# A four-stage graph network kernel: semaphores cleared once, edge counts made in two other stages, layer norms by block

## The chip, the cores and the metric

The kernel runs on one core of a Trainium2 chip. The metric is the time of one execution on the device in microseconds (us), the median of three runs. A core has a matrix engine (TensorE, PE in the rows; PEld is its loading of weights), a vector engine (VectorE, DVE), an engine for activations (ScalarE, ACT), GpSimd (POOL) and SyncE (SP), which here only issues DMAs and, between stages, clears semaphores. The five run on their own and wait for one another by semaphores. TensorE's granted clock is 1.00 at 2.4 GHz and 0.50 at 1.2 GHz.

## What is computed

A graph of 1024 nodes with 512 features and 17408 directed edges goes through four graph layers. Each is followed by a residual sum and a layer norm (the last layer has the same form, only its inner work differs):

```python
edge_index = jnp.stack([src, dst])
x = _layernorm(x + _L0_gnn_ref(x, edge_weight, W_gcn, b_gcn, W_mlp, b_mlp, edge_index))   # graph convolution, 2 layers
x = _layernorm(x + _L1_gnn_ref(x, edge_index, Ws, Wb, a_w, a_b))                         # attention, 8 heads
x = _layernorm(x + _L2_gnn_ref(x, edge_attr_4, edge_attr_32, edge_index, ...))           # interaction over edges
x = _layernorm(x + _L3_gnn_ref(x, wc, wn, bias, edge_index))                             # graph conv

def _layernorm(x, axis=-1, eps=1e-05):
    m = jnp.mean(x, axis=axis, keepdims=True)
    v = jnp.var(x, axis=axis, keepdims=True)
    return (x - m) / jnp.sqrt(v + eps)

def _L3_gnn_ref(x, wc, wn, bias, edge_index):          # cut
    sums = segment_sum(beta[dst], src)
    counts = segment_sum(ones, src)                    # number of edges of a node
    return alpha + sums / counts[:, None] + bias
```

The last layer divides by the number of edges of each node; these numbers are the edge counts of this document.

## The kernel before

`build_program` (L1873) runs the stages one after the other. Each stage is one or more blocks of five instruction streams, one for each engine, and a block ends when all five have reached its end. The node features stay in SBUF as eight blocks of 128 nodes, `c.x`. `NB` is 8, `FB` is 4.

- Order the edges (`order_edges`), then `build_adjacency`: one-hot products add up `c.pair`, which holds for each pair of node blocks a 128x128 tile of summed weights (`adjacency`) and one of numbers of edges (`counts`). From here on the numbers of edges don't change.
- `gcn`, the graph convolution. Its last loop goes over eight blocks: TensorE multiplies (L757), VectorE scales, adds to `c.x` and takes statistics (L822 to L832, `measure`). Behind the loop stands the layer norm.
- `gat`, attention, in two blocks: one prepares scores, the other runs over 64 tiles (8 node blocks by 8 heads). For each tile ScalarE and VectorE make the probabilities, TensorE transposes them (L1032) and multiplies (L1043). Every eight tiles VectorE divides the heads, adds them to `c.x` and takes statistics (`take_heads`, L1083 to L1090). Behind the loop stands the layer norm.
- `interaction` in three blocks: `interaction_nodes`, the node stage, transposes the nodes, loads weights (SyncE, L1183 to L1196) and makes tables; `interaction_edges` goes over the edges; `interaction_out` makes the result and the layer norm.
- `graph_conv`, the last layer, with a layer norm of its own.

In the node stage TensorE's order is: transposes (L1235, L1238), 64 products of a `counts` tile with a column of ones (L1242, each runs as two instructions), then, behind waits for the transposes' copies, the loads (`all_loaded`) and the copied counts (`numbers_out`), two products for `p0` (L1250) and the products of the gates (L1257, L1259). ScalarE copies the transposes, then the counts into `c.numbers` (L1306), waits for the loads, makes `p0` (L1310), and takes a root (L1313) as soon as VectorE has the squares (L1349 to L1353). SyncE stores the rows of the tiles (L1201), then waits for the near rows and stores the tables (L1206, L1209).

`layer_norm` (L537) gives three pieces. `measure` takes the statistics of one block. `scale`, on VectorE, waits for all of them, aggregates the eight blocks (L559), adds epsilon (L562), waits for ScalarE's root (L553), takes the reciprocal (L564) and scales eight blocks of 128x512 (L566). `root` is ScalarE's only share.

`semaphore` (L56) takes a semaphore and notes it in `c.used`. `clear_semaphores` (L62) is a block of its own in which SyncE clears all that were noted, one instruction for each; then they are given back. It stands between stages at five places: behind `order_edges`, `build_adjacency`, `gcn`, `gat` and `interaction`. The border between the two blocks of `gat` and those within `interaction` have none.

## Time and profile before

| | us |
|---|---|
| median of three runs | 1544.84 |
| lowest and highest run | 1543.94, 1546.96 |
| span of the profiled execution | 1540.5 |
| TensorE, VectorE, ScalarE, GpSimd busy | 1389.5, 1134.6, 779.7, 711.1 |

The span goes from the first to the last instruction of one execution that the profiler recorded; the rows below all come from it. The difference to the median, 4.3 us, is what lies around the span and what one run differs from another. A row of the timeline gives the start, the time, the engine, the line, the operation, what is written and read, and in brackets for how long the engine had been idle and what ended that. "PEq" in a bracket stands for the end of a block, which all engines wait for.

### The profile page before, as it was taken

What the parts mean: (1) busy time and instruction counts of PE and PEld (TensorE: products, weight loads), DVE (VectorE), ACT (ScalarE), POOL (GpSimd) and SP (SyncE); (2) the same over time, 40 slices, a digit from 0 to 9 for tenths busy, and PEclk for the clock granted to TensorE, in tenths of its full rate; (3) what the DMA queues carried; (4) which work ended last, traced back from release to release, by engine and by line L of the source; (5) the groups of instructions that cost most, each with busy time, mean ns of one, the idle gap of its engine ahead of it and who ended that gap; (6) DMA issues with size and microseconds to landing.
All of it is one profiled execution on the core that took longest, in us unless ns stands there. A gap on an engine that the chain in (4) does not pass through costs nothing. (4 is left out here: it accounts for less than half of the span.)

```text
span 1540.5 us, 22563 instructions
## 1 busy us (share of the span) xinstructions
PE 1389.5 (90%) x6840; PEld 827.7 (54%) x6850; DVE 1134.6 (74%) x2016; ACT 779.7 (51%) x1997; POOL 711.1 (46%) x752
## 2 busy tenths in 40 slices
PE   5589899899997989999787699999999999985998
PEld 3245587644443568999784444444444444433443
DVE  8976588771307379999725599999999999996023
ACT  2155355300000269888614288787878788861100
POOL 0000299537760056000004588888888888840000
PEclk9889999999998889898858899999999999997999
DMA  8992000100000302300011544445444544401001
GB/s 234 57 171 92 1 1 1 46 9 16 15 15 0 110 11 42 49 1 1 1 37 41 188 155 150 143 145 154 146 141 151 153 144 142 150 25 45 18 14 41
DMA packets 96901, 117.82 MB, mean 76 GB/s; under 512 B 50057, under 2 KB 78153, under 8 KB 96785
## 3 DMA queue, kind: packets, MB, share of 16 engines
q1 hardware_dynamic: 80433, 44.83, 15.8%
q0 software_dynamic: 16352, 71.55, 15.0%
q8 instruction: 60, 0.98, 0.3%
q14 instruction: 56, 0.46, 0.1%
HBM read 96.02 MB, written 11.55 MB: 70 GB/s over the span
## 5 line engine op out<-in xcount | busy, mean ns | idle before, releaser
L637 POOL DMA_INDIRECT records<-recs,place_i x136 | 143.2, 1053 | 134.0 <-POOLq L871 55.3
L431 POOL TENSOR_SCALAR hot_i<-iota_row,il 128x128 f32<-128x128 bf16 x125 | 108.0, 881 | 179.1 <-DVE il L453 172.2
L1437 POOL DMA_INDIRECT far<-far_rows,far_node x150 | 167.3, 1115 | 44.4 <-issue 24.5
L1043 PE MATMUL sum_ps<-wx,early_weights 128*128 128x65 f32 x1024 | 138.1, 294 | 12.2 <-DVE early_weights L1075 12.2
L1043 PEld LDWEIGHTS sum_ps<-wx,early_weights 128*128 128x128 f32 x1024 | 135.9, 214 | 13.8 <-DVE early_weights L1075 13.8
L1585 ACT ACTIVATE far<-far,recs 128x128 f32<-128x128 f32 x450 | 138.6, 386 | 0.0
L367 PE MATMUL perm_ps<-hot_high,hot_low 128*128 128x400 f32 x272 | 97.4, 522 | 21.3 <-ACT hot_high L237 21.3
L747 PE MATMUL gcn_ps<-pair,hs 128*128 128x512 f32 x256 | 112.0, 600 | 3.2 <-DVE hs L815 3.2
L1482 PE MATMUL near_ps<-near_parts,hot_t 128*128 x450 | 88.1, 333 | 10.7 <-DVE hot_t L1614 10.6
L1574 ACT ACTIVATE pair<-f_ps,recs 128x256 f32<-128x256 f32 x150 | 72.1, 481 | 50.5 <-PE s_ps L1518 50.5
L530 PE MATMUL built_ps<-hot_i,hot_j 128*128 128x256 f32 x400 | 94.4, 379 | 0.0
L1644 DVE TENSOR_TENSOR pair<-pair,s_ps 128x1024 f32<-128x1024 f32 x75 | 90.6, 1208 | 0.0
L822 DVE SCALAR_TENSOR_TENSOR h<-gcn_out_ps,root_p,bias_gcn 128x512 f32<-128x512 f32 x16 | 12.0, 751 | 104.4 <-PE gcn_out_ps L757 104.4
L445 ACT ACTIVATE hot_i<-hot_i,w_sorted 128x128 f32<-128x128 f32 x200 | 61.1, 388 | 54.6 <-DVE hot_i L476 54.6
L367 PEld LDWEIGHTS perm_ps<-hot_high,hot_low 128*128 128x128 f32 x272 | 53.9, 199 | 64.4 <-DVE hot_low L310 22.5
L1518 PE MATMUL f_ps<-w,soft 32*128 32x512 f32 x300 | 84.5, 640 | 3.6 <-DVE soft L1636 3.6
L1518 PE MATMUL s_ps<-w,soft 32*128 32x512 f32 x300 | 84.5, 640 | 0.0
L747 PEld LDWEIGHTS gcn_ps<-pair,hs 128*128 128x128 f32 x256 | 49.2, 192 | 65.1 <-issue 61.1
L530 PEld LDWEIGHTS built_ps<-hot_i,hot_j 128*128 128x128 f32 x400 | 75.8, 189 | 15.1
L1032 PE MATMUL turn_ps<-ident,prob 128*128 128x128 f32 x512 | 77.3, 301 | 7.0 <-ACT prob L1005 6.8
L1063 DVE SCALAR_TENSOR_TENSOR z<-s_all,t_j,z 128x1024 f32<-128x1024 f32 x64 | 82.0, 1281 | 1.7 <-ACT z L998 1.7
L237 ACT ACTIVATE hot_high<-hot_high,ratio 128x200 f32<-128x200 f32 x136 | 51.7, 451 | 61.5 <-DVE hot_high L314 61.5
(337 smaller groups left out, 3254.2 us busy)
## 6 DMA issues: line engine op xcount, KB each, us to landing
pair<-zeros SPq DMA_DIRECT2D x1, 8576.0 KB
places<-local_rows SPq DMA_DIRECT2D x75, 64.0 KB, 3.8
s_all<-s_rows SPq DMA_DIRECT2D x8, 512.0 KB, 8.2
records<-empty_record SPq DMA_DIRECT2D x1, 2925.0 KB, 63.0
far<-far_rows,far_node POOLq DMA_INDIRECT x150, 4.7
recs<-in_edge_attr SPq DMA_DIRECT2D x1, 2176.0 KB, 26.7
records<-recs,place_i POOLq DMA_INDIRECT x136, 2.2
w_gcn<-in_L_gnn_W_gcn SPq DMA_DIRECT2D x2, 1024.0 KB, 7.7
```

Source lines behind the costliest of these rows:

```text
L367: last = nc.tensor.matmul(perm_ps[:], hot_low[:, g % HR, k, :], hot_high[:, g % HR, k, :, :], start=False, stop=False)
L431: nc.gpsimd.tensor_scalar(hot_i[:, g % 2, k, 1, :], c.iota_row[:], il[:, t + k:t + k + 1], None, ALU.is_equal).then_inc(hot_i_ready, 1)
L530: nc.tensor.matmul(out, hot_j[:, g % 2, k, :], hot_i[:, g % 2, k, :, :], start=False, stop=False)
L637: c.nc.gpsimd.indirect_dma_start(c.rows[:, :], bass.IndirectOffsetOnAxis(ap=c.place_i[:, t:t + 1], axis=0), c.recs[:, t, :], None).then_in ...
L747: last = nc.tensor.matmul(ps[u % 4][:], hs[:, b, f * P:f * P + P], adjacency(c, b, half * FB, FB), start=(b == 0), stop=(b == NB - 1))
L1043: last = nc.tensor.matmul(sum_ps[b % 2][:, h // 4, at:at + DH + 1], prob_t[:, n % PS, k, :], wx[:, k, h, :], start=(k == 0), stop=(k == NB ...
L1063: nc.vector.scalar_tensor_tensor(z[:, n % ZS, :], s_all[:, h, :], t_j[:, h, b:b + 1], z[:, n % ZS, :], ALU.add, ALU.max).then_inc(leaked, 1)
L1437: nc.gpsimd.indirect_dma_start(far[:, u % UNROLL, k, :], None, c.far[:, :], bass.IndirectOffsetOnAxis(ap=far_node[:, t:t + 1], axis=0)) \
L1482: last = nc.tensor.matmul(near_ps[:, k, 0:3 * MUL], hot_t[:, u % 3, k * P:k * P + P], c.near[:, bass.ds(block_of, 1), n, P1_AT:X_AT], star ...
L1518: last = nc.tensor.matmul(to, soft[rows, :], c.w_2[rows, :], start=True, stop=True)
L1585: last = nc.scalar.activation(far[:, r, k, m * MUL:(m + 1) * MUL], far[:, r, k, (4 + m) * MUL:(5 + m) * MUL], ACT.Copy, scale=c.recs[:, u ...
L1644: nc.vector.tensor_tensor(weight[:, b, :, :, :], weight[:, b, :, :, :], s_ps[:].rearrange("p k (a v) -> p k a v", a=4), ALU.mult).then_inc ...
```

## The change

Five edits, in this order in the diff:

- `clear_semaphores` and its five calls are gone. `finish_stages` notes the semaphores of all stages up to attention ahead of the node stage, and `clear_finished` clears them on SyncE within the node stage, between the stores of the tile rows and the wait for the near rows. Those of the later stages are not cleared. Three semaphores for loaded inputs are noted now as well.
- `count_edges` makes the products of the edge counts. At the end of `gcn` TensorE makes the first four columns into `ps[0]`, at the end of the second block of `gat` the other four into `turn_ps[0]`; ScalarE copies them into `c.numbers` behind its share of the norm. The 64 products, their copy and the wait for it leave the node stage.
- `measure` aggregates the block before it (`settle`), so `scale` has one aggregation left.
- A new small instruction makes `centre`, which is the mean times minus the reciprocal root.
- VectorE scales five blocks, ScalarE the other three (`BY_SCALAR`), as an identity with scale and bias.

The norm of `graph_conv` is not touched.

```diff
-def clear_semaphores(c):
-
-    with c.nc.Block() as block:
-        @block.sync
-        def _(sp):
-            for one in c.used:
-                sp.sem_clear(one)
-    c.semaphores.close()
-    c.used = []
+def finish_stages(c):
+
+    c.finished, c.finished_stack = c.used, c.semaphores
+    c.used, c.semaphores = [], ExitStack()
+
+
+def clear_finished(c, sp):
+
+    for one in c.finished:
+        sp.sem_clear(one)
...
+def count_edges(c, blocks, to, ready):
+
+    for b in blocks:
+        for k in range(NB):
+            last = c.nc.tensor.matmul(to[:, b:b + 1], counts(c, k, b), c.ones[:, 0:1], start=(k == 0),
+                                      stop=(k == NB - 1))
+    last.then_inc(ready, 1)
...
+BY_SCALAR = 3
...
-    def measure(b, y):
+    def measure(dve, b, y):
         nc.vector.bn_stats(stats[:, b, :], y).then_inc(measured, 1)
-
-    def root(act):
-
-        act.wait_ge(variance_ready, 2)
+        if b:
+            settle(dve, b - 1)
+
+    def settle(dve, b):
+
+        dve.wait_ge(measured, b + 1)
+        nc.vector.bn_aggr(moments[:, b, :], stats[:, b, :]).then_inc(settled, 1)
+
+    def root(act, y, out):
+
+        act.wait_ge(variance_ready, 1)
         nc.scalar.activation(spread[:], spread[:], ACT.Sqrt).then_inc(root_ready, 1)
-
-    def scale(dve, chain, y, out):
-
-        dve.wait_ge(measured, NB)
-        for b in range(NB):
-            last = nc.vector.bn_aggr(moments[:, b, :], stats[:, b, :])
-        last.then_inc(variance_ready, 1)
-        dve.wait_ge(variance_ready, 1)
+        act.wait_ge(centre_ready, 1)
+        for b in range(NB - BY_SCALAR, NB):
+            nc.scalar.activation(out(b), y(b), ACT.Identity, bias=centre[:, b:b + 1], scale=spread[:, b:b + 1]) \
+                .then_inc(scaled, 1)
+
+    def scale(dve, y, out):
+
+        settle(dve, NB - 1)
+        dve.wait_ge(settled, NB)
         nc.vector.tensor_scalar(spread[:], moments[:, :, 1], EPS, None, ALU.add).then_inc(variance_ready, 1)
         dve.wait_ge(root_ready, 1)
-        chain(nc.vector.reciprocal(spread[:], spread[:]))
-        for b in range(NB):
-            last = nc.vector.tensor_scalar(out(b), y(b), moments[:, b, 0:1], spread[:, b:b + 1],
-                                           ALU.subtract, ALU.mult)
-        chain(last)
+        nc.vector.reciprocal(spread[:], spread[:]).then_inc(shrink_ready, 1)
+        dve.wait_ge(shrink_ready, 1)
+        nc.vector.scalar_tensor_tensor(centre[:], moments[:, :, 0], -1.0, spread[:], ALU.mult, ALU.mult) \
+            .then_inc(centre_ready, 1)
+        for b in range(NB - BY_SCALAR):
+            nc.vector.tensor_scalar(out(b), y(b), moments[:, b, 0:1], spread[:, b:b + 1], ALU.subtract, ALU.mult) \
+                .then_inc(scaled, 1)
+        dve.wait_ge(scaled, NB)
...
@@ gcn, TensorE behind its last product, and ScalarE behind its last copy @@
+                count_edges(c, range(FB), ps[0], numbers_ready)
-                root(act)
+                root(act, lambda b: c.x[:, b, :], lambda b: c.x[:, b, :])
+                act.wait_ge(numbers_ready, 1)
+                nc.scalar.copy(c.numbers[:, 0:FB], ps[0][:, 0:FB])
...
@@ gat, second block: ScalarE and TensorE behind the last tile @@
-                root(act)
+                root(act, lambda b: c.x[:, b, :], lambda b: c.x[:, b, :])
+                act.wait_ge(numbers_ready, 1)
+                nc.scalar.copy(c.numbers[:, FB:NB], turn_ps[0][:, 0, FB:NB])
                 add_up(TILES - 1)
+                count_edges(c, range(FB, NB), turn_ps[0][:, 0, :], numbers_ready)
...
@@ interaction, and interaction_nodes on SyncE, TensorE and ScalarE @@
+        finish_stages(c)
         interaction_nodes(c)
+        c.finished_stack.close()
...
+            clear_finished(c, sp)
             rows = c.far.rearrange("(b p) r -> p b r", p=P)
             sp.wait_ge(near_out, NB)
...
-            for b in range(NB):
-                for k in range(NB):
-                    last = nc.tensor.matmul(ps[5][:, b:b + 1], counts(c, k, b), c.ones[:, 0:1], start=(k == 0),
-                                            stop=(k == NB - 1))
-            last.then_inc(numbers_ready, 1)
             pe.wait_ge(turned_out, NB)
             pe.wait_ge(loaded, all_loaded)
-            pe.wait_ge(numbers_out, 1)
...
-            act.wait_ge(numbers_ready, 1)
-            nc.scalar.copy(c.numbers[:], ps[5][:, 0:NB]).then_inc(numbers_out, 1)
             act.wait_ge(loaded, all_loaded)
...
@@ build_program: the five calls @@
-                clear_semaphores(c)
```

## Rows read from the trace of the kernel before

**Rows 1.** Page, part 1: busy us, share of the span, instructions.

```profile
PE 1389.5 (90%) x6840; PEld 827.7 (54%) x6850; DVE 1134.6 (74%) x2016; ACT 779.7 (51%) x1997; POOL 711.1 (46%) x752
```

**Rows 2.** Timeline, VectorE's first instruction behind five borders, and behind one without clearing.

```profile
175.66 0.27 DVE L451 TENSOR_SCALAR il_i<-code_i 128x200 int32<-128x200 int32 x1 [2.29 <-PEq L64]
...
299.92 0.06 DVE L790 MEMSET one_gcn<- 128x1 f32 x1 [1.39 <-PEq L64]
...
495.54 0.72 DVE L935 TENSOR_SCALAR pair<-pair 128x1024 f32<-128x1024 f32 x1 [1.85 <-PEq L64]
...
774.53 0.43 DVE L1339 SCALAR_TENSOR_TENSOR i_local<-block_of_sup,recs 128x150 f32<-128x150 f32 x1 [2.83 <-PEq L64]
...
1418.68 1.68 DVE L1842 TENSOR_SCALAR counted_rows<-x_sb,numbers 128x512 f32<-128x512 f32 x4 [4.46 <-PEq L64]
...
1387.86 4.91 DVE L1709 TENSOR_TENSOR pair<-pair,own_rows 128x512 f32<-128x512 f32 x8 [0.32 <-PEq L1399]
```

**Rows 3.** Timeline of the node stage.

```profile
781.50 25.03 PE L1242 MATMUL node_ps<-ones,pair 128*128 128x1 f32 x128
...
784.92 0.85 SPq L1201 DMA_DIRECT2D local_rows<-tile_rows  x2
787.82 0.17 DVE L1344 TENSOR_SCALAR b_g_neg<-b_g 128x2 f32<-128x2 f32 x1 [12.86 <-DMA w_f<-in_L_gnn_W_f]
...
793.18 1.23 DVE L1353 TENSOR_TENSOR length<-length,pair 128x1024 f32<-128x1024 f32 x1
806.57 0.17 ACT L1306 COPY numbers<-node_ps 128x8 f32<-128x8 f32 x1 [24.21 <-PE node_ps L1242]
...
806.88 3.75 PE L1250 MATMUL node_ps<-x_t,w_pre 128*128 128x512 f32 x4 [0.35 <-ACT numbers L1306]
...
811.26 1.04 ACT L1313 ACTIVATE length<-length 128x1024 f32<-128x1024 f32 x1
...
812.35 1.13 PE L1257 MATMUL node_ps<-x_t,w_g 128*128 128x512 f32 x2 [1.72 <-ACT length L1313]
...
833.70 0.39 SPq L1206 DMA_DIRECT2D far_rows<-near_rows  x1
```

**Rows 4.** Timeline at the two ends, and one aggregation of the last layer.

```profile
485.62 0.75 DVE L822 SCALAR_TENSOR_TENSOR h<-gcn_out_ps,root_p,bias_gcn 128x512 f32<-128x512 f32 x1 [0.50 <-PE gcn_out_ps L757]
...
488.58 0.64 DVE L559 BATCH_NORM_AGGREGATE moments_gcn<-stats_gcn 128x2 f32<-128x6 f32 x8
...
489.94 3.74 DVE L566 TENSOR_SCALAR x_sb<-x_sb,moments_gcn,spread_gcn 128x512 f32<-128x512 f32 x8
...
760.26 3.68 PE L1043 MATMUL sum_ps<-wx,early_weights 128*128 128x65 f32 x32
...
767.96 3.74 DVE L566 TENSOR_SCALAR x_sb<-x_sb,moments_gat,spread_gat 128x512 f32<-128x512 f32 x8
...
1495.52 0.18 DVE L1862 BATCH_NORM_AGGREGATE moments_conv<-stats_conv 128x2 f32<-128x6 f32 x1
```

**Rows 5.** Windows: length, busy us (instructions) by engine, PEclk, DMA share, GB/s.

```profile
600.00:700.00 100.00, 93.07 (x743) 92.13 (x741) 93.71 (x121) 87.02 (x86) 5.52 (x5) 0.88 0.22 32
```

**Rows 6.** Windows at the two ends and over the edge counts, same columns.

```profile
485.60:490.40 4.80, 0.00 (x0) 0.00 (x0) 4.30 (x15) 0.21 (x1) 0.00 (x0) 1.00 0.00 0
490.50:495.40 4.90, 0.00 (x0) 0.00 (x0) 3.18 (x7) 0.00 (x0) 0.00 (x0) 0.50 0.00 0
763.95:766.90 2.95, 0.00 (x0) 0.00 (x0) 2.75 (x10) 0.00 (x0) 0.00 (x0) 1.00 0.00 0
767.00:774.40 7.40, 0.00 (x0) 0.00 (x0) 4.35 (x14) 0.21 (x1) 0.00 (x0) 0.50 0.00 0
...
784.00:806.00 22.00, 22.00 (x106) 22.00 (x105) 6.41 (x7) 0.00 (x0) 0.00 (x0) 0.50 0.04 8
```

**Rows 7.** Waits of VectorE in attention's loop: us in total, times, longest.

```profile
DVE early_weights L1075 <- PE turn_ps L1032: 12.9, 5, 4.0
```

More of the change, by code:

```diff
@@ L543, in layer_norm @@
     spread = sbuf(c, f"spread_{name}", [P, NB], F32, stack)
-    measured, variance_ready, root_ready = (
-        semaphore(c, f"{what}_{name}") for what in ("blocks_measured", "variance_ready", "roots_ready"))
-    def measure(b, y):
-        nc.vector.bn_stats(stats[:, b, :], y).then_inc(measured, 1)
-    def root(act):
-        act.wait_ge(variance_ready, 2)
-        nc.scalar.activation(spread[:], spread[:], ACT.Sqrt).then_inc(root_ready, 1)
-    def scale(dve, chain, y, out):
-        dve.wait_ge(measured, NB)
-        for b in range(NB):
-            last = nc.vector.bn_aggr(moments[:, b, :], stats[:, b, :])
-        last.then_inc(variance_ready, 1)
-        dve.wait_ge(variance_ready, 1)
+    centre = sbuf(c, f"centre_{name}", [P, NB], F32, stack)
@@ new lines, in layer_norm @@
+    measured, settled, variance_ready, root_ready, shrink_ready, centre_ready, scaled = (
+        semaphore(c, f"{what}_{name}") for what in (
+            "blocks_measured", "blocks_settled", "variance_ready", "roots_ready", "shrink_ready", "centres_ready",
+            "blocks_scaled"))
+    def measure(dve, b, y):
+        nc.vector.bn_stats(stats[:, b, :], y).then_inc(measured, 1)
+        if b:
[3 more added lines that the diff above has]
+        nc.vector.bn_aggr(moments[:, b, :], stats[:, b, :]).then_inc(settled, 1)
@@ L608, in gcn_inputs @@
     c.w_sorted = sbuf(c, "w_sorted", [P, T2], F32, stack)
[L609 to L610 removed]
+    c.first_in = semaphore(c, "first_weights_loaded")
+    c.gcn_in = semaphore(c, "gcn_inputs_loaded")
 def load_gcn_weights(c, sp, l, loaded):
@@ L832, in _ @@
                             chain(nc.vector.tensor_tensor(c.x[:, b, :], c.x[:, b, :], h[:, b % 4, :], ALU.add))
-                            measure(b, c.x[:, b, :])
-                scale(dve, chain, lambda b: c.x[:, b, :], lambda b: c.x[:, b, :])
+                            measure(dve, b, c.x[:, b, :])
+                scale(dve, lambda b: c.x[:, b, :], lambda b: c.x[:, b, :])
 def gat(c):
@@ L1100, in _ @@
                 take_heads(NB - 1)
-                scale(dve, chain, lambda b: c.x[:, b, :], lambda b: c.x[:, b, :])
+                scale(dve, lambda b: c.x[:, b, :], lambda b: c.x[:, b, :])
 HID = 32
@@ L1150, in interaction_nodes @@
     f1_cleared, first_part, rest_step = (semaphore(c, "node_" + n) for n in ("f1_cleared", "first_part", "rest_step"))
-    numbers_ready, numbers_out = (semaphore(c, "node_" + n) for n in ("numbers_ready", "numbers_out"))
     places_turned, places_out, places_made = (semaphore(c, "places_" + n) for n in ("turned", "out", "made"))
@@ L1720, in _ @@
                                                      ALU.mult, ALU.add))
-                measure(b, c.x[:, b, :])
-            scale(dve, chain, lambda b: c.x[:, b, :], lambda b: c.x[:, b, :])
+                measure(dve, b, c.x[:, b, :])
+            scale(dve, lambda b: c.x[:, b, :], lambda b: c.x[:, b, :])
         @block.scalar
@@ L1729, in _ @@
                     .then_inc(turned_out, 1)
-            root(act)
+            root(act, lambda b: c.x[:, b, :], lambda b: c.x[:, b, :])
         @block.tensor
```

12 lines of the change are left out of this document (4 added, 8 removed).

## The prediction

> **What bounds the kernel now.** I read the busy table of the page first, then the timeline at each border between stages, then the whole timeline of the node stage, and last the granted clock in short windows around the places that receive the edge counts. The busy table [rows 1] has TensorE at 90% of the 1540.5 us, but that is an average over stages with different limits, so it prices none of this change. What counts is who is late at the places the change touches, and these are four.
>
> First, the five borders that clear semaphores. VectorE's idle time there is put down to the end of a block [rows 2]: 2.29, 1.39, 1.85, 2.83 and 4.46 us, 12.82 us together, in which no engine works. The border without a clearing takes 0.32 us [rows 2]. Second, the node stage [rows 3]: TensorE makes the edge counts for 25.03 us, from 781.50 to 806.53, and everything else waits behind them: ScalarE's copy of the counts, then the first products at 806.88, then the root at 811.26. The other conditions of that root are long met: VectorE has the squares ready at 794.41 (793.18 + 1.23). Third, the ends of graph convolution and attention [rows 4]: TensorE is done at 485.6 and at 763.94, and VectorE alone works on to 493.68 and 771.70. Fourth, the attention loop, where VectorE is busy 93.71 of 100 us and TensorE 93.07 [rows 5]: an instruction added to VectorE there lies on the path.
>
> **The change part by part.**
>
> *Semaphores.* By the code the five clearings handle 26, 10, 19, 36 and 64 semaphores, 155 in all. The idle times of rows 2 lie on a line over these counts: (4.46 - 1.39) / (64 - 10) = 0.057 us for one, and 0.82 us for none, which is a second block's border and the usual one. Without clearing blocks each border should take 0.32 us. Saved: 12.82 - 5 x 0.32 = 11.2 us. What is moved: the clearings of the first four stages, now 104 (155 - 64, plus 4 + 4 of the longer norms, 2 of the counts, 3 inputs' semaphores), come on SyncE's queue behind the stores of the tile rows, which end at 785.77, and ahead of the wait for the near rows [rows 3]. They take 104 x 0.057 = 5.9 us, to 791.7. Queued behind them are the stores of the far rows, at 833.70 before and some 16 us earlier afterwards, so about 25 us of cover remain; if that were gone, the edge stage would start up to 5.9 us later. The last stages' semaphores are cleared nowhere; that costs nothing within the span. A side effect at the first border: TensorE idles 1.9 us less before the bias products, which may spare it a stretch at 1.2 GHz. I take 0, and up to 1.8 us of gain as the other end, by what the far end of the node stage's four products loses at half clock (3.75 us for four, [rows 3], half of it).
>
> *Counts out of the node stage.* Without them the first products wait for the loads, whose last one lets VectorE start at 787.82 [rows 3]. They then take 3.75 us at the same 1.2 GHz as before, ScalarE's two outputs end about 792.4, and the squares of 794.41 are now the last to come. The root moves from 811.26 to 794.44: 16.8 us. What can take some of it back is the clock: before, the first gate products came 1.7 us after those four and ran at full speed; now they come some 4 us after. If they start at half speed, the first exponential waits for four instructions at 0.94 us (3.75 / 4, [rows 3]) in place of half that, so 1.9 us are lost; the products behind it hide behind VectorE's chain. I take the middle, a saving of 15.9 us, between 14.9 and 16.8.
>
> *Counts into the two ends.* Each end gets 32 of the 64 products, 64 of 128 instructions. What they cost depends on the clock. In the node stage, 784 to 806 us, 105 of them took 22 us at a granted clock of 0.50, 1.2 GHz, although TensorE was busy without a break [rows 6]: 0.21 us each. At full clock, 2.4 GHz, half of that, 0.105 us, is my estimate. At both ends the clock in the trace stays at 1.00 for a while after the last dense product and then falls to 0.50: 1.00 until 490.4 (4.8 us) and until 766.9 (3.0 us) [rows 6]. There TensorE was idle; I take the same two times for the counts, since one-column products did not hold the clock up either. Graph convolution: 4.8 us at full clock for 45 instructions, 19 left at 0.21, 4.0 us; the end is 485.6 + 8.8 = 494.4. ScalarE's copy starts 0.04 us later and takes 0.17 [rows 3], with the hand-over 0.25 in all: 494.7, where 493.68 stood: 1.0 us later. Attention: 3.0 us for 28, 36 left, 7.5 us; 763.94 + 10.5 + 0.25 = 774.7 where 771.70 stood: 3.0 us later. Together +4.0 us. ScalarE's new wait for the counts has nothing queued behind it but the stage's end, and VectorE's new wait for all scaled blocks neither. Bounds: all at full clock, 6.7 us each, end at 492.6 and 770.9, -1.9 us together; all at half clock, 13.4 us each, 499.3 and 777.6, +11.5 us together.
>
> Here a rule of the Trainium skill speaks for another result. The row shows a TensorE busy 22.00 of 22.00 us at 0.50 [rows 6]. "TensorE: Matmul & The Clock Gate", in "What's actually happening", says that the throttled state is the default and that activity releases it, and "Why this matters for your kernels" warns only of idle gaps; by that the counts, back to back behind dense products, would keep 2.4 GHz and the sum would be 5.9 us better. That row of this trace speaks against it.
>
> *Layer norms.* Before, from the aggregation at 488.58 to the last block at 493.68 are 5.10 us [rows 4]: 0.64 for eight aggregations, 0.72 for adding, root and reciprocal, 3.74 for eight blocks. After: one aggregation left, 0.18 + 0.03; the same 0.72; the centres, one more small instruction, 0.24 with its wait; five blocks, 3.74 x 5/8 = 2.34. That is 3.5 us, 1.6 less. ScalarE's three blocks lie beside the five: its 128x1024 root took 1.04 us [rows 3], so one of 512 columns takes between 0.52 and 1.04, three 1.6 to 3.1 us; nearest is half plus some fixed part, about 2.0, hidden. If it is 3.1, 0.8 us of the 1.6 go. Behind graph convolution and attention the norm then ends at 492.1 and 770.1, ahead of the counts, so there it gains nothing. Only behind the interaction do 1.6 us count, and there the seven aggregations inside the loop must be paid. Their price: batched 0.64 / 8 = 0.08 us, alone 0.18 [rows 4] plus some 0.03; I take 0.1, nearer the batch, because the aggregation waits for the block before and nothing waits for it. Interaction: -1.6 + 7 x 0.1 = -0.9 us (-1.0 to +0.7). Attention: 6 x 0.1 = +0.6 us inside the loop (0 if VectorE's 12.9 us of waits for TensorE [rows 7] swallow it, 1.3 at most). Graph convolution: nothing, since VectorE waits 0.50 us for TensorE in each block [rows 4].
>
> By a rule of the Trainium skill these small pieces cost more: "VectorE: DVE Perf Modes", section on the TRN2 errata, has a fixed cost per instruction of about 150 cycles at 0.96 GHz, an estimate of 0.16 us for each of the 13 and 2.0 us in place of 1.3. Rows 4 show 0.08 us each in a batch of eight.
>
> *Sum*, against the profiled execution: -11.2 - 15.9 + 4.0 - 0.9 + 0.6 = -23.4 us, 1540.5 to 1517.1 us of span. The median of the runs is 1544.84, 4.3 us above that span; nothing in the change touches what lies around it, so I forecast 1544.84 - 23.4 = 1521.4 us.
>
> **The rivals.**
>
> *A, the counts keep full clock*: the sum gains 5.9 us more, 1515.5 us. For it: dense products lie right ahead; against it: the 22 us at 0.50 [rows 6].
>
> It is also what the rule of the Trainium skill's page on the clock gate would give.
>
> *B, the counts run at half clock from their first instruction*: 7.5 us worse, 1528.9 us. For it: 22 of the 25 us of the one-column run in the node stage were at 0.50 [rows 6]; attention itself has stretches at half clock (0.88 on average between 600 and 700 us [rows 5]), and its end may fall into one. Against it: at both ends the clock held for 3 us and more.
>
> *C, slower: attention falls to half clock for good.* After each block's division of the heads TensorE idles a moment and then runs some microseconds at 1.2 GHz; 0.88 over 100 us [rows 5] means 24 us at half clock. The added aggregation lengthens that idle moment. One us more at half clock costs at most 0.5 us, so the 23.4 us are eaten once 47 us more of the loop run at half clock, about as much again as its two hundred us have now at that rate. If the half-clock share of the loop rose from about a quarter to three quarters, 100 us more, it would cost 50 us: 1571 us. Against it: 0.1 us is little beside the 25 us that each of the eight blocks takes.
>
> *D, the change doesn't do what it says in the node stage*: another wait holds the root, for example the loads come later because SyncE reaches them with the engines, 3 us sooner after the last stores. It would have to be 8 us later to halve the saving: 1529 us. The loads' landing of 787.82 is set by SyncE's own issue order, which is not changed, so this is unlikely.
>
> **How the numbers follow.** Forecast 0.64, A 0.14, B 0.13, C 0.02, D 0.04; 0.03 for effects that I don't see, half of them on either side. The forecast's own range, with the unknown costs, is 1517 to 1526; the range given, 1515.0 to 1529.0, takes in A and B and leaves out the far bounds. A difference under 0.2%, 3.1 us, can't be told from no change here. Faster 0.96, same 0.02, slower 0.02.
>
> **What would show it.** Right: VectorE's idle time at the five borders falls to about 0.3 us; SyncE's wait for the near rows follows the stores of the tile rows by more than 5 us; the root of the node stage comes 20 us after the stage's first instruction and not 37; after both ends TensorE runs 9 to 11 us of counts, the clock falls to 0.50 within them, and ScalarE's copy of the counts is the last instruction of the stage; the interaction's norm takes 3.5 us behind its last statistics. Wrong: borders that stay over 1 us; counts at 0.11 us throughout (A) or at 0.21 throughout (B); a granted clock in attention well below 0.88; a root that still waits for TensorE or for a load.

## The result and the profile after

The changed kernel takes 1522.03 us in the median of four runs (1520.86 to 1523.10), where the kernel before took 1545.45 in the runs beside it: a ratio of 0.9843, 95% interval 0.9827 to 0.9860, 23.4 us less. The forecast was 1521.4 us, 23.4 us less. The profiled execution has a span of 1518.8 us where the sum gave 1517.1, and 1520.86 us as its own time. So the sum of the steps was 1.7 us too hopeful in the span, and the median lies 3.2 us above the span and not 4.3. The two errors nearly cancel: the change is worth 21.6 to 26.7 us by the interval, and that forecast and median agree to less than 1 us is luck. In each run for which the span is on record, the time lies 1.8 to 2.2 us above it. So some 2.4 of the 4.3 us, which the forecast carried over, were something else: the profiled execution of the kernel before was that much faster than its median. The stage times below compare with that fast execution.

The stages, each from its first instruction on VectorE or SyncE to the first of the next, tell where the 21.7 us of the span came from. The steps of the prediction stand beside them, put together by stage.

| stage (with its end and border) | before | after | difference | by the steps |
|---|---|---|---|---|
| order | 175.66 | 173.85 | -1.8 | border -2.0 |
| build | 124.26 | 123.68 | -0.6 | border -1.1 |
| graph convolution | 195.62 | 193.66 | -2.0 | border -1.5, counts +1.0 |
| attention | 278.94 | 280.10 | +1.2 | border -2.5, counts +3.0, aggregations +0.6 |
| node stage | 86.89 | 72.03 | -14.9 | -15.9 |
| edge stage | 526.49 | 527.22 | +0.7 | 0 |
| interaction's output | 30.77 | 25.49 | -5.3 | border -4.1, norm -0.9 |
| last layer | 121.87 | 122.77 | +0.9 | 0 |

The busy table of the page after answers to [rows 1]: the engines do as much as before, in a span that is shorter.

```profile
PE 1387.7 (91%) x6840; PEld 825.2 (54%) x6850; DVE 1130.7 (74%) x2010; ACT 787.1 (52%) x2007; POOL 712.0 (47%) x752
```

The five borders, which answer to [rows 2]: the timeline of the kernel after, each stage's first instruction on VectorE, and at two of them ScalarE's copy of the counts, the last work ahead of the border.

```profile
173.85 0.27 DVE L461 TENSOR_SCALAR il_i<-code_i 128x200 int32<-128x200 int32 x1 [0.54 <-PEq L204]
...
297.53 0.06 DVE L821 MEMSET one_gcn<- 128x1 f32 x1 [0.59 <-PEq L431]
...
490.73 0.16 ACT L805 COPY numbers<-gcn_ps 128x4 f32<-128x4 f32 x1 [2.61 <-PE gcn_ps L133]
...
491.19 0.73 DVE L968 TENSOR_SCALAR pair<-pair 128x1024 f32<-128x1024 f32 x1 [3.05 <-PEq L749]
...
770.88 0.16 ACT L1058 COPY numbers<-turn_ps 128x4 f32<-128x4 f32 x1 [4.76 <-PE turn_ps L133]
...
771.34 0.43 DVE L1369 SCALAR_TENSOR_TENSOR i_local<-block_of_sup,recs 128x150 f32<-128x150 f32 x1 [5.20 <-PEq L1001]
...
1396.47 1.68 DVE L1872 TENSOR_SCALAR counted_rows<-x_sb,numbers 128x512 f32<-128x512 f32 x4 [0.90 <-PEq L1728]
```

The idle times of 3.05 and 5.20 us are not the border's: VectorE had ended its norm and waited for the counts. From the end of the copy to the next instruction are 0.30 us (490.89 to 491.19, 771.04 to 771.34). All five together now leave 2.6 us (0.54 + 0.59 + 0.30 + 0.30 + 0.90) of the 12.82.

The node stage, which answers to [rows 3]: the timeline of the kernel after, and under it SyncE's wait from the view of the waits (us in total, times, longest).

```profile
780.86 0.85 SPq L1238 DMA_DIRECT2D local_rows<-tile_rows  x2
782.86 0.17 DVE L1374 TENSOR_SCALAR b_g_neg<-b_g 128x2 f32<-128x2 f32 x1 [11.09 <-DMA w_f<-in_L_gnn_W_f]
782.97 3.75 PE L1282 MATMUL node_ps<-x_t,w_pre 128*128 128x512 f32 x4 [4.79 <-DMA w_f<-in_L_gnn_W_f]
...
789.48 1.06 ACT L1343 ACTIVATE length<-length 128x1024 f32<-128x1024 f32 x1 [2.03 <-DVE length L1383]
790.59 2.08 PE L1289 MATMUL node_ps<-x_t,w_g 128*128 128x512 f32 x2 [3.86 <-ACT length L1343]
...
795.55 1.27 ACT L1352 ACTIVATE expo<-node_ps,b_g_neg 128x512 f32<-128x512 f32 x2
...
SPq L1244 <- ACT near_rows L1356: 27.1, 1, 27.1
```

The root now comes 18.2 us after the stage's first instruction (771.29) and not 36.8, and what it waits for is named: VectorE's squares, and these the loads. The two gate products take 2.08 us where [rows 3] had 1.13: they run at half clock. From the root to the exponential are 6.1 us; before it was 4.5, from the root of [rows 3] to this row of the timeline before:

```profile
815.72 1.26 ACT L1322 ACTIVATE expo<-node_ps,b_g_neg 128x512 f32<-128x512 f32 x2
```

SyncE is free for its next wait at 788.2 (815.29 - 27.1), 6.5 us behind the tile rows' stores (781.71); those are the clearings, and 27.1 us of cover were left.

The two ends, which answer to [rows 4, 6]: the timeline of the kernel after (a row that begins within a run of products covers the rest of the run from there), and windows with the granted clock, with the columns of [rows 5].

```profile
481.63 9.06 PE L133 MATMUL gcn_ps<-ones,pair 128*128 128x1 f32 x64
486.71 3.98 PE L133 MATMUL gcn_ps<-ones,pair 128*128 128x1 f32 x18
485.78 2.36 DVE L593 TENSOR_SCALAR x_sb<-x_sb,moments_gcn,spread_gcn 128x512 f32<-128x512 f32 x5
...
759.97 10.87 PE L133 MATMUL turn_ps<-ones,pair 128*128 128x1 f32 x64
763.24 7.61 PE L133 MATMUL turn_ps<-ones,pair 128*128 128x1 f32 x35
...
485.00:486.00 1.00, 1.00 (x11) 1.00 (x11) 0.68 (x4) 0.31 (x2) 0.00 (x0) 1.00 0.00 0
487.00:488.00 1.00, 1.00 (x7) 1.00 (x6) 1.00 (x3) 1.00 (x2) 0.00 (x0) 0.50 0.00 0
764.00:765.00 1.00, 1.00 (x7) 1.00 (x6) 1.00 (x3) 1.00 (x2) 0.00 (x0) 0.50 0.00 0
```

This is the step on which rivals A and B hung. Behind graph convolution 46 instructions run at full clock, (9.06 - 3.98) / 46 = 0.11 us each, and the last 18 at 0.22. Behind attention it is 29 and 35. TensorE is busy without a break while its clock falls. The norms end at 488.14 and 766.14, so at both ends the counts are last. How soon the clock falls differs from kernel to kernel: over the five profiled executions that make one-column counts at both ends (four kernels, one of them twice), the counts took 8.9 to 10.0 us behind graph convolution and 10.9 to 12.2 behind attention.

The norm behind the interaction, where no counts stand: the timeline of the kernel after, with the loop's last two blocks, and then the same end in the kernel before.

```profile
1388.36 0.17 DVE L571 BATCH_NORM_AGGREGATE moments_interaction<-stats_interaction 128x2 f32<-128x6 f32 x1
1388.44 0.26 DVE L1745 TENSOR_TENSOR scalars<-inter_out_ps,b_o 128x128 f32<-128x128 f32 x1
...
1390.31 0.26 DVE L1745 TENSOR_TENSOR scalars<-inter_out_ps,b_o 128x128 f32<-128x128 f32 x1
...
1391.49 0.69 DVE L564 BATCH_NORM_STATS2 stats_interaction<-x_sb 128x6 f32<-128x512 f32 x1
...
1393.20 2.37 DVE L593 TENSOR_SCALAR x_sb<-x_sb,moments_interaction,spread_interaction 128x512 f32<-128x512 f32 x5
1393.32 2.22 ACT L579 ACTIVATE x_sb<-x_sb,centre_interaction,spread_interaction 128x512 f32<-128x512 f32 x3 [0.47 <-DVE centre_interaction L590]
```

```profile
1405.39 0.27 DVE L1715 TENSOR_TENSOR scalars<-inter_out_ps,b_o 128x128 f32<-128x128 f32 x1
...
1407.20 0.27 DVE L1715 TENSOR_TENSOR scalars<-inter_out_ps,b_o 128x128 f32<-128x128 f32 x1
...
1408.40 0.69 DVE L548 BATCH_NORM_STATS2 stats_interaction<-x_sb 128x6 f32<-128x512 f32 x1
...
1410.48 3.73 DVE L566 TENSOR_SCALAR x_sb<-x_sb,moments_interaction,spread_interaction 128x512 f32<-128x512 f32 x8
```

From the last statistics to the last block are 4.08 us (1391.49 to 1395.57) in place of 5.81 (1408.40 to 1414.21). One aggregation lasts 0.17 us, but the next instruction starts 0.08 us behind its start, and a block of the loop takes 1.87 us (1388.44 to 1390.31) in place of 1.81.

### The profile page after: what moved, and what is told of

Same layout as the page of the kernel before. It is cut to its first block and busy times, and to the rows that moved or that the text cites. A ratio compares the mean times of both kernels' runs of the same rounds, so it can differ in the third digit from the quotient of the medians.

```text
span 1518.8 us, 22461 instructions
## 1 busy us (share of the span) xinstructions
PE 1387.7 (91%) x6840; PEld 825.2 (54%) x6850; DVE 1130.7 (74%) x2010; ACT 787.1 (52%) x2007; POOL 712.0 (47%) x752
## 5 line engine op out<-in xcount | busy, mean ns | idle before, releaser
L1078 PEld LDWEIGHTS sum_ps<-wx,early_weights 128*128 128x128 f32 x1024 | 135.5, 213 | 16.8 <-DVE early_weights L1111 16.8
L1512 PE MATMUL near_ps<-near_parts,hot_t 128*128 x450 | 88.1, 333 | 10.5 <-DVE hot_t L1644 10.5
```

What stands on the lines that cost most here:

```text
L1078: last = nc.tensor.matmul(sum_ps[b % 2][:, h // 4, at:at + DH + 1], prob_t[:, n % PS, k, :], wx[:, k, h, :], start=(k == 0), stop=(k == NB ...
L1512: last = nc.tensor.matmul(near_ps[:, k, 0:3 * MUL], hot_t[:, u % 3, k * P:k * P + P], c.near[:, bass.ds(block_of, 1), n, P1_AT:X_AT], star ...
```

## The experiments

Each ratio is to the kernel before, in runs on the same chip (its medians there were 1546.87 in the first four comparisons, 1546.89 in the next four and 1547.45 in the last three).

**One part at a time.** Three kernels have one part of the change each, on top of the kernel before.

The semaphores alone:

```diff
-                clear_semaphores(c)
...
+        finish_stages(c)
...
+            clear_finished(c, sp)
```

> The kernel before with the semaphore part alone: no clearing blocks, the clearings of the first four stages on SyncE in the node stage. Forecast's step: the five borders fall from 12.8 us of idle VectorE to about 1.6 us, the clearings hide behind the edge counts, 11.2 us less than before, about 1534. Rival: the borders shorten by less, or SyncE's clearings delay the stores of the node stage (up to 6 us): 1539 or more. A third possibility from the trace after: less idle time ahead of graph convolution keeps TensorE's clock up over its first products, 1.4 us more: 12.6 us less.

Measured: ratio 0.9917 (0.9900 to 0.9933), 12.8 us less, between 10.4 and 15.5. The 11.2 us of the forecast lie inside, and so does the third possibility. Its profile, of the fastest of its six runs, speaks against that possibility: graph convolution's first products took 15.67 us, where they took 15.37 before. VectorE's idle time at the five borders is 0.54, 0.59, 0.54, 0.55 and 0.55 us there, 2.77 together, so the borders themselves give 10.05 us. The profile also has a part that I had not named: the node stage, which still makes the counts there, is 3.9 us shorter (82.96 us), because more of the transposes and counts ran at full clock (the counts took 22.5 us there and 25.03 before).

The counts alone:

```diff
+                count_edges(c, range(FB), ps[0], numbers_ready)
...
+                count_edges(c, range(FB, NB), turn_ps[0][:, 0, :], numbers_ready)
...
-                    last = nc.tensor.matmul(ps[5][:, b:b + 1], counts(c, k, b), c.ones[:, 0:1], start=(k == 0),
```

> The kernel before with the edge counts alone moved to the two ends. Forecast's steps: node stage 15.9 us shorter, graph convolution's end 1.0 us later, attention's end 3.0 us later: 11.9 us less than before, about 1533. By the trace after the node stage gives 14.9: 10.9 us less. Rival: without the shorter norms nothing else changes at the ends, so if the counts cost more than I said (half clock throughout) it is 6 us less only.

Measured: ratio 0.9951 (0.9936 to 0.9966), 7.6 us less, between 5.3 and 9.9: less than expected. The node stage is 71.80 us long, as it should be, and graph convolution is 0.8 us longer. The loss is in attention, 8.7 us longer. Two rows, the loop over the 64 tiles as one window (from its first transpose to its last product) and the counts behind it:

```profile
557.46:769.89 212.43, 198.16 (x1538) 195.70 (x1538) 186.95 (x239) 177.39 (x173) 39.74 (x37) 0.86 0.12 19
...
769.73 12.20 PE L132 MATMUL turn_ps<-ones,pair 128*128 128x1 f32 x64
```

The counts take 12.2 us, since the clock falls sooner here, 1.5 us behind the last dense product, and the loop takes 212.4 us at a mean granted clock of 0.86. In the other two kernels it is this:

```profile
550.30:760.14 209.84, 195.04 (x1538) 192.22 (x1538) 187.14 (x245) 177.20 (x173) 39.74 (x37) 0.88 0.12 19
```

```profile
556.13:763.94 207.81, 195.43 (x1536) 193.08 (x1536) 186.75 (x239) 177.45 (x173) 39.63 (x37) 0.87 0.12 19
```

The first is the kernel after, the second the kernel before. So the loop is 4.6 us longer than before and the counts take 1.3 us more than in the kernel after. Why the loop comes out so differently isn't settled: over all the kernels here this loop, in which no product differs, took from 206.6 us at 0.89 to 212.4 us at 0.86, and the mean clock alone doesn't order the times, as the two rows above show.

The norms alone:

```diff
+        if b:
+            settle(dve, b - 1)
...
+        for b in range(NB - BY_SCALAR, NB):
+            nc.scalar.activation(out(b), y(b), ACT.Identity, bias=centre[:, b:b + 1], scale=spread[:, b:b + 1]) \
```

> The kernel before with the layer norms alone. No counts stand behind the norms of graph convolution and attention here, so all three norms should show their shorter tail: 1.6 us each, less the aggregations in the loops (0.6 in attention, 0.7 behind the interaction): 3.5 us less than before, about 1541.5. With the tail and the step of one aggregation as the trace after has them (1.7 and 0.07 us) it would be 4.2 us less. Rival: the page's fixed cost of 0.16 us for each small instruction: 1.6 x 3 - 13 x 0.16 = 2.7 us less. If the three parts alone add up to more than the change as a whole, the difference (about 3 us) is what the norms lose behind the counts.

Measured: ratio 0.9980 (0.9971 to 0.9988), 3.1 us less, between 1.9 and 4.5. The interval holds all three values and doesn't part them. The rows of its profile do show the shorter tail at all three norms: from the last statistics to VectorE's last block are 4.08 us behind graph convolution, 4.08 behind attention and 4.09 behind the interaction, in place of 5.8 each time. The three parts alone add up to 12.8 + 7.6 + 3.1 = 23.5 us, as much as the whole change gives, with an uncertainty of some 4 us. That the norms lose about 3 us behind the counts can't be seen in this total: it lies within that uncertainty, and the counts alone came out worse than they should.

**The width of the counts.** The changed kernel with products that are 128 columns wide, of which one is used:

```diff
-            last = c.nc.tensor.matmul(to[:, b:b + 1], counts(c, k, b), c.ones[:, 0:1], start=(k == 0),
+            last = c.nc.tensor.matmul(to[:, b % FB, :], counts(c, k, b), c.ones[:], start=(k == 0),
```

> The changed kernel, with the counts' products made 128 columns wide (one column of each result is used, the others are thrown away). Theory 1: one-column products let TensorE's clock fall, and wider ones hold it: granted clock 1.00 to the end of the counts at both places, 64 instructions at 0.116 us, 7.4 us in place of 9.1 and 10.9, the first transposes of the next stages at full clock too: 5 to 8 us less than the changed kernel. Theory 2: the clock falls some microseconds after the last dense products whatever follows: then the wide products take 0.23 us each in the second half, and the kernel is the same or 1 us slower.

Measured: ratio 0.9825 (0.9806 to 0.9845). Over the counts theory 1 holds to 0.1 us. The timeline at both ends and two windows:

```profile
484.35 7.31 PE L133 MATMUL gcn_ps<-ones,pair 128*128 128x128 f32 x64
...
763.01 7.36 PE L133 MATMUL turn_ps<-ones,pair 128*128 128x128 f32 x64
...
488.00:490.00 2.00, 2.00 (x20) 2.00 (x20) 1.78 (x6) 1.53 (x3) 0.00 (x0) 1.00 0.00 0
767.00:769.00 2.00, 2.00 (x21) 2.00 (x20) 2.00 (x5) 2.00 (x3) 0.00 (x0) 1.00 0.00 0
```

The clock stays at 1.00 to the end, and the counts take 7.3 us in place of 9.1 and 10.9. In the total little of it arrives, not the 5 to 8 us of theory 1: the interval holds the ratio of the changed kernel. What the transposes of the node stage win is waited off at the loads, for which TensorE waits 8.2 us instead of 4.8, and graph convolution's first products (15.67 us, see the last experiment) and attention's loop (211.1 us at 0.86) fell out worse this time.

**The price of a clearing.** The changed kernel with the clearings ahead of the node stage's loads:

```diff
+            clear_finished(c, sp)
             for to, name in loads:
...
-            clear_finished(c, sp)
             rows = c.far.rearrange("(b p) r -> p b r", p=P)
```

> The changed kernel with the clearings on SyncE moved ahead of the node stage's loads, where nothing hides them. Theory of the forecast: a clearing takes about 0.06 us (0.057 from the borders before; in the trace after, SyncE is 6.5 us between the tile rows' stores and its wait for the near rows, 104 clearings), so the loads land, and the node stage ends, 5.9 to 6.5 us later than in the changed kernel, 78 us of stage in place of 72. Rival: most of what the borders cost was the extra block and not the clearings: 2 us or less.

Measured: ratio 0.9881 (0.9866 to 0.9896), some 6 us more than the changed kernel. The timeline of its node stage, the stage's first instruction, SyncE's first load and the end of VectorE's wait for the loads:

```profile
769.83 0.43 DVE L1369 SCALAR_TENSOR_TENSOR i_local<-block_of_sup,recs 128x150 f32<-128x150 f32 x1 [5.57 <-PEq L1001]
776.32 0.84 SPq L1221 DMA_DIRECT2D w_pre<-in_L_gnn_W_pre  x2
788.86 0.17 DVE L1374 TENSOR_SCALAR b_g_neg<-b_g 128x2 f32<-128x2 f32 x1 [18.60 <-DMA w_f<-in_L_gnn_W_f]
```

SyncE is 6.5 us late, and from that first instruction to the edge stage are 78.1 us, 6.1 more than the 72.0 of the changed kernel: 0.06 us for each of the 104. So in their place behind the stores they are hidden, and where nothing hides them they cost what the slope of the borders said.

**Where else the counts can stand.** The changed kernel with wide counts at places where TensorE idles: three columns behind graph convolution, one behind attention, four behind the interaction's last product, copied behind ScalarE's share of that norm.

```diff
-                count_edges(c, range(FB), ps[0], numbers_ready)
+                count_edges(c, range(FB - 1), ps[0][:].rearrange("p (b n) -> p b n", b=FB), numbers_ready)
...
-                count_edges(c, range(FB, NB), turn_ps[0][:, 0, :], numbers_ready)
+                count_edges(c, range(FB - 1, FB), turn_ps[0][:, 0:FB, :], numbers_ready)
...
+            count_edges(c, range(FB, NB), ps[0][:].rearrange("p (b n) -> p b n", b=FB), numbers_ready)
```

> The changed kernel with 128-column counts placed where TensorE idles: three columns (24 products) behind graph convolution, one (8 products) behind attention, four (32 products) behind the interaction's last products, beside its norm. If the counts are what ends the two stages last: graph convolution ends with its norm, 2.5 us earlier than in the changed kernel, attention 4.7 us earlier; behind the interaction nothing is lost but a copy (0.2 us), and as TensorE is then busy till 3 us ahead of the last layer, that layer's first products run at 2.4 GHz and save up to 3.6 us (8.90 against 7.03 us for sixteen before, 9.75 after). Together 7 to 11 us less than the changed kernel, about 1512. Rival: the counts were not last, or the time comes back at the next stage's loads: 0 to 3 us.

Measured: 1509.33 us, ratio 0.9765 (0.9749 to 0.9781). That is 0.0078 below the changed kernel, 12 us (some 8 to 16 by the two intervals), where 7 to 11 were expected. In its profile graph convolution is 2.5 us shorter than in the changed kernel, attention 6.2 and the last layer 2.7; of attention's 6.2 us, 2.4 are in the loop (207.5 us), which no edit touched. Its timeline at graph convolution's end and from the interaction to the last layer:

```profile
480.58 5.52 PE L133 MATMUL gcn_ps<-ones,pair 128*128 128x128 f32 x48
487.65 3.69 PE L928 MATMUL gat_ps<-ident,x_sb 128*128 128x128 f32 x32 [1.54 <-PEq L749]
...
1376.86 7.31 PE L133 MATMUL inter_ps<-ones,pair 128*128 128x128 f32 x64
1387.24 7.11 PE L1829 MATMUL conv_sum_ps<-pair,x_sb 128*128 128x512 f32 x16 [3.07 <-PEq L1729]
```

The counts are done before the norms, and the last layer's first sixteen products take 7.11 us at full clock, where the changed kernel, with TensorE idle for 10.15 us ahead of them, had this:

```profile
1396.09 9.75 PE L1825 MATMUL conv_sum_ps<-pair,x_sb 128*128 128x512 f32 x16 [10.15 <-PEq L1728]
```

The same places with one-column products:

```diff
-            last = c.nc.tensor.matmul(to[:, b % FB, :], counts(c, k, b), c.ones[:], start=(k == 0),
+            last = c.nc.tensor.matmul(to[:, b % FB, 0:1], counts(c, k, b), c.ones[:, 0:1], start=(k == 0),
```

> The kernel with the counts at idle places, with one-column products as in the changed kernel. It parts place from width. Place alone: graph convolution's and attention's ends are set by their norms, 2.5 + 4.7 us less than the changed kernel. What width added there, the full clock at the start of attention (2.5 us) and in the last layer's first products (2.7 us), should be gone: about 5 us more than the wide one, 1514. Rival: the clock at these two starts was luck, and the narrow one is as fast.

Measured: 1518.28 us, ratio 0.9806 (0.9785 to 0.9827), some 6 us above the wide one by the ratios: the width is worth about half of what place and width bring together, 2 to 10 us by the two intervals, and the rival is out. The timeline at the start of attention and behind the interaction:

```profile
491.12 6.09 PE L928 MATMUL gat_ps<-ident,x_sb 128*128 128x128 f32 x32 [1.54 <-PEq L749]
...
1385.00 11.88 PE L133 MATMUL inter_ps<-ones,pair 128*128 128x1 f32 x64
1397.36 8.71 PE L1829 MATMUL conv_sum_ps<-pair,x_sb 128*128 128x512 f32 x16 [0.49 <-PEq L1729]
```

The first row is 2.4 us longer than in the kernel with wide counts (3.69), behind the same idle time of 1.54 us. Behind the interaction the one-column products outlast the norm, by 2 us (27.57 us for the output stage in place of 25.56), and the next products start at half clock though TensorE idled only 0.49 us ahead of them (8.71 us in place of 7.11). That is 6.0 us together.

**What is late next in the node stage.** The changed kernel with the squares ahead of VectorE's wait for the loads:

```diff
+            dve.wait_ge(turned_out, NB)
+            chain(nc.vector.tensor_tensor(length[:], x_t[:, 1, :], x_t[:, 1, :], ALU.mult))
...
             dve.wait_ge(loaded, all_loaded)
```

> The changed kernel with VectorE's squares put ahead of its wait for the loads in the node stage. My reading of the stage after: the root waits for the squares (789.45) and they wait for the loads (782.86), which they don't need. Then the root comes at about 784.5, 5 us sooner, and the gates' products follow the first two products directly (786.7 in place of 790.6): 3.9 us less, the gate products at the same half clock or better. Rival: the first exponential still comes behind something else (the table load, the half clock), 1 us or nothing.

Measured: 1517.80 us, ratio 0.9824 (0.9807 to 0.9840), 3 us less than the changed kernel by the ratios, but the two intervals overlap and don't part them. In the profile its node stage is 3.1 us shorter (68.97), where 3.9 were expected. The squares start at 779.09, before the loads have landed. What is next in turn are the first products: ScalarE's two outputs of them stand ahead of the root on its queue, and the root begins directly behind them, at 788.37.

```profile
784.40 3.35 PE L1282 MATMUL node_ps<-x_t,w_pre 128*128 128x512 f32 x4 [6.04 <-DMA w_f<-in_L_gnn_W_f]
...
788.37 1.05 ACT L1343 ACTIVATE length<-length 128x1024 f32<-128x1024 f32 x1
```

Both edits together:

> Both edits, counts at idle places and squares ahead of the loads: their sum, 11 to 15 us less than the changed kernel, about 1508, if they don't meet; they meet only at TensorE's clock in the node stage, which may move 2 us either way.

Measured: 1508.90 us, ratio 0.9750 (0.9737 to 0.9763). Beside the 0.9765 of the idle places alone this can't be told apart; the node stage is 1.2 us shorter (69.66 against 70.84).

Two columns moved from the ends into the node stage's wait for the loads:

```diff
+            count_edges(c, range(2, FB), ps[5][:].rearrange("p (b n) -> p b n", b=FB), numbers_ready)
             pe.wait_ge(turned_out, NB)
             pe.wait_ge(loaded, all_loaded)
```

> As the kernel with both edits (counts at idle places, squares ahead of the loads), but two columns behind graph convolution, two in the node stage's wait for the loads, four behind the interaction, none behind attention. If the products in the wait for the loads hold TensorE's clock, the first two products of the node stage, 3.75 us at 1.2 GHz, take 2 us, and the first exponential comes 1.7 us sooner: 1 to 2 us less than the kernel with both edits, about 1507. Rival: TensorE's order puts the counts in the way of the loads' products, or the clock falls later instead: the same or 1 us more.

Measured: 1507.63 us, ratio 0.9749 (0.9730 to 0.9769), the same as the one before. In the profile the node stage is 3.4 us longer than there (73.04) and attention 3.3 us shorter. The reason that I gave failed: the loads landed 4.9 us behind the counts, and the first products ran at half clock again.

```profile
768.40 3.74 PE L133 MATMUL node_ps<-ones,pair 128*128 128x128 f32 x32
777.05 3.75 PE L1281 MATMUL node_ps<-x_t,w_pre 128*128 128x512 f32 x4 [4.91 <-DMA w_f<-in_L_gnn_W_f]
```

So the three kernels with wide counts at idle places, at 1509.33, 1508.90 and 1507.63 us, beat both kernels, the changed one by 12 us and more.

**How steady the stages are.** The changed kernel once more:

> The changed kernel again, unchanged, to compare with on the same chip and to see how far its stages differ between two profiled executions: 1520 to 1524, every stage within 0.5 us of its first profile if the stages are steady; if TensorE's clock at the stages' starts and in attention's loop falls differently from one execution to the next, graph convolution and attention differ by 2 us and more.

Measured: 1523.20 us, ratio 0.9841 (0.9825 to 0.9856). Build, node stage, edge stage, output and last layer are within 0.05 us of the first profile; the order stage is 0.7 us shorter, attention 0.4 longer, graph convolution 2.6 longer. The first products of graph convolution in the first profile and in this one:

```profile
297.50 13.97 PE L755 MATMUL deg_b<-pair,ones 128*128 128x512 f32 x32 [3.26 <-PEq L431]
```

```profile
296.79 15.67 PE L755 MATMUL deg_b<-pair,ones 128*128 128x512 f32 x32 [3.26 <-PEq L431]
```

The same program, the same 3.26 us of idle time ahead: once the clock stayed up, once it fell for a while. Over all the profiles here with this short border, these products took 13.97 us twice and 15.67 eight times; before, they were at 15.37:

```profile
299.89 15.37 PE L727 MATMUL deg_b<-pair,ones 128*128 128x512 f32 x32 [4.06 <-PEq L64]
```

The node stage has the same length twice, 72.0 and 72.1 us, but not the same inside. The last load was issued 9.5 us after the stage's first instruction in both and landed 2.1 us later in the first and 3.5 in the second, so the root came at 18.2 and 19.6 us, and the rest of the stage made up for it. The page "TensorE: Matmul & The Clock Gate" of the Trainium skill says in "What's actually happening" that the activity is judged on a schedule that runs on by itself and doesn't start with the kernel, so that the point of a change differs between runs; the two rows of the changed kernel agree.

## Why the prediction was right, step by step

**Semaphores: right.** The price of a clearing was to be 0.057 us, from a line through the borders; in the open it came out at 6.1 / 104 = 0.059. The cover of "about 25 us" is 27.1. The borders keep 2.6 us and not 1.6, but the largest rest, 0.90 at the last, is VectorE alone: TensorE, which the last layer waits for, starts 0.52 us behind the norm (1395.57 to 1396.09). The part alone gave 12.8 us (10.4 to 15.5) where 11.2 were forecast. But the part alone shows 10.05 us at the borders, so of its 12.8 us some come from elsewhere, the node stage's clock among them. The gain in clock that I bounded at 1.8 us and took as 0 at the first border showed at the second, in the first profiled execution only, and there by luck: graph convolution's first products took 13.97 and 15.67 us after, 15.37 before.

**Node stage: the mechanism right, two sizes off.** What the steps named is late next: the squares, behind the loads. Rival D, later loads, is out. The root came 18.6 us sooner against the stage's start (36.8 to 18.2), not 16.8, since the loads landed 11.6 us after its first instruction and not 13.3. That landing is not fixed: in the second execution of the same program it came at 13.0, and in the experiments' kernels that issue the loads first it was between 12.5 us (the counts alone) and 14.3 (two columns in the node stage). The loss at the gate products, of which I took half, came nearly in full: 6.1 us from root to exponential in place of 4.5. And one sentence failed, that "the products behind it hide behind VectorE's chain": TensorE has a granted clock of 0.54 from 807.2 to 818.4, 11 us long, where before it had 3.3 us at 0.50 (828.4 to 831.7), and the second gate products end 1.6 us later against the first exponential, the stage 0.5 us more behind them. The stage gave 14.9 us and not 15.9, just at the end of the range for this step.

**Counts at the two ends: right, within 0.4 us.** Forecast 8.8 and 10.5 us, measured 9.06 and 10.87; 45 instructions at full clock behind graph convolution and 28 behind attention were forecast, 46 and 29 were found, at 0.11 and 0.22 us for the 0.105 and 0.21 of the estimate. The closeness is in part luck: I took the two times at full clock from an idle TensorE, and over the kernels here the clock fell 4.0 to 5.3 us behind the first count in graph convolution and 1.7 to 3.2 in attention. Rivals A and B, which gave 6.7 and 13.4 us for either end, are out in all of them. The rule in "Why this matters for your kernels" of the Trainium skill's page "TensorE: Matmul & The Clock Gate", which names only idle gaps as what lowers the clock, would have given A; the clock fell with TensorE busy 1.00 of 1.00 us, and it stayed at 1.00 when the same products were 128 columns wide. Row and experiment decide against that rule as I read it.

**Norms: right.** The tail shrank by 1.73 us for the 1.6 forecast; ScalarE's three blocks took 2.22 us (2.0 forecast) and end with VectorE's five, at 1395.54 and 1395.57, so nothing is left to shift there. An aggregation in the loop costs 0.06 to 0.07 us and not 0.1. The fixed cost of some 150 cycles in the section on the TRN2 errata of the Trainium skill's page "VectorE: DVE Perf Modes", an estimate of 0.16 us, is about what one aggregation lasts (0.17 us); what it adds to a chain is less than half of that, because the next instruction starts before it has ended. The output stage gave 5.3 us for 5.0.

**Attention and rival C: not seen, but not idle.** The stage was to grow by 1.1 us and grew by 1.2, but that is no evidence for the 0.6 us of the aggregations. The loop over the tiles took 207.8 us before, 209.8 after and 209.9 in the second execution, and over the other kernels it took 206.6 to 211.1 us with the aggregations and 207.9 and 212.4 without. Such swings hide a term of 0.6 us. The counts alone lost 4.6 us in the loop, a tenth of C's price; as that kernel has no aggregation in its loop, C's reason, the added aggregation, is not what did it.

**What I had at nothing.** The edge stage was 0.7 us longer. It has two lengths over all kernels here, 526.4 to 527.5 and 529.2 to 529.5 us, whatever was changed, and I have no reason for it. The last layer was 0.9 us longer: its first sixteen products took 9.75 us for 8.90, more of them at half clock. So most of the terms that failed are of one kind, stretches of TensorE at half clock that fell elsewhere or were longer; the edge stage, the moment the loads landed and 1 us at the borders are not. Stage by stage the first execution is off by 0.1 to 1.5 us, of either sign, and this cancels to 1.7 us; the second, with a span of 1521.1 us, is off by 4.0.

## What to carry to other kernels

Work that is moved "to where the engine is idle" is free only if it ends before what else ends that stage, so compare its end with the other engine's, not with its start: the counts overran their norms by 2.5 and 4.7 us, and a better choice of places, with wide products, gave half as much again as the whole change. Price small instructions by how much later the next one starts and not by how long they last. And where a change shifts idle times of TensorE, give each following burst of products a term of either sign, from the rows at both clocks.

## What was not expected of the hardware

- A product of one column and one of 128 columns take the same time at full clock (0.110 and 0.114 us an instruction), but under the one-column ones the granted clock fell to 0.50, 5.1 us behind the first of them in graph convolution and 3.3 in attention, and under the wide ones it was 1.00 throughout. Over all the profiles here it fell in each of the fifteen long runs of one-column counts, 1.7 to 5.3 us behind the first (only a run of sixteen, 1.9 us long, ended before), and in none of the eleven runs of wide counts. What about them holds the clock is not shown.
- Behind one-column products the next products started at half clock almost without an idle time (8.71 us for sixteen behind 0.49 us); behind wide ones they were at full clock after 3.07 us of idle time (7.11 us for sixteen) and at half after 4.91 (3.75 us for four).
- Two executions of one program can differ by 2.6 us in one stage with the same idle time ahead. 1.7 us of it are in its first products, and the mean granted clock from the first product to the last dense one was 0.99 in one (297.50 to 481.80) and 0.97 in the other (296.79 to 483.90).
